# Unread products of constants in the matmul engine's waits of a graph layer and attention kernel

### Which function is being tuned?

```python
x = x + gnn(layernorm(x))         # 625 rows of 512; relu(h_self + sums of relation messages over 10000 edges)
xn = l2norm(layernorm(x)) * gamma                       # then the attention layer
q = (xn @ Wq + bq).reshape(.., 8, 16, 128);  k, v = split(xn @ Wkv + bkv)
w = silu(k @ aw1 + b1) @ aw2 + b2                       # 625 x 100 mixing weights
w = (softmax(w, -1) / s + softmax(w, -2) / L) / 2
kc, vc = w^T k, w^T v                                   # 100 mixed keys and values in each of 8 groups
z = softmax(q kc^T / sqrt(128)) vc                      # 128 heads of 128
h1 = silu(l2norm(z) * g1 @ w1 + b1)
out = x + silu(l2norm(h1) * g2 @ w2 + b2)
```

### What was edited?

A helper `unread` issues a number of float32 products of two constants, the identity as the one operand and a tile of ones as the other, 128 columns each, into the last 128 columns of a PSUM bank whose contents there are not read. It takes no semaphore and raises none. It is called in front of eleven waits of the matmul engine between the message sums and the end of the first unit's turns and values (the call in `turn` has count 0 at the first block); the diff is complete.

```diff
+        def unread(count, bank):
+
+            for _ in range(count):
+                pe.matmul(ps[:, bank, 384:512], ident[:, :], ones[:, :], start=True, stop=True)
+
         pe.wait_ge(S["bself_lo"], 1)
         for b in range(NB):
             pe.matmul(ps[0:RB, b, :], ones_r[:, :], bself_l[:, :], start=False, stop=True).then_inc(S["agg_mm"], 1)
+        unread(22, 5)
 
         pe.wait_ge(S["x1_ready"], NB)
         transpose_rows(1)
...
         mm.then_inc(S["hid_mm"], 1)
+        unread(4, 5)
         pe.wait_ge(S["hid_ready"], 1)
...
         mm.then_inc(S["wt_mm"], 1)
+        unread(5, 5)
         pe.wait_ge(S["wt_ready"], 1)
...
         mm.then_inc(S["wt_t"], 1)
+        unread(7, 5)
         pe.wait_ge(S["wt2_ready"], 1)
...
         mm.then_inc(S["wt_t"], 1)
 
+        unread(13, 6)
         pe.wait_ge(S["w_ready"], 1)
...
+        unread(7, 2)
         pe.wait_ge(S["kf_ready"], 1)
...
             def turn(j):
                 q = NB * v + j
+                if first(v):
+                    unread((0, 5, 9, 4, 11)[j], 7)
                 pe.wait_ge(S["prob_ready"], q + 1)
...
                 if h == 0:
+                    if first(v):
+                        unread(6, 7)
                     pe.wait_ge(S["att_lo"], NB * (v + 1))
```

### Where does the old version spend its time?

One profiled execution on the slowest core, in us unless ns is written; L12 is line 12 of the kernel. 1 busy time (PEld: TensorE's weight loads), 2 busy tenths in 40 slices (PEclk: granted clock), 3 DMA queues, 4 the chain that ended last, 5 costly groups with the idle time before them and its releaser, 6 DMA issues.

```text
span 2112.3 us, 34362 instructions
## 1 busy us (share of the span) xinstructions
PE 2015.6 (95%) x12526; PEld 1890.7 (90%) x12526; DVE 1308.7 (62%) x2437; ACT 720.0 (34%) x1062; POOL 972.4 (46%) x893
## 2 busy tenths in 40 slices
PE   6999999777899999999999999999999999999997
PEld 5877776336899999999999999999999999999995
DVE  5897666764555556665665555666566555566565
ACT  2113343531333333333333333333333333333342
POOL 2565546740444444444444444444444444444444
PEclk9999999769899999999999999999999999999998
DMA  4457766771111211122111121112211112111121
GB/s 153 155 180 248 251 234 178 206 245 57 68 64 65 84 63 63 63 78 88 66 65 63 64 82 63 63 63 77 89 66 64 63 64 83 63 63 63 61 77 42
DMA packets 58408, 208.66 MB, mean 99 GB/s; under 512 B 6988, under 2 KB 11116, under 8 KB 45298
## 3 DMA queue, kind: packets, MB, share of 16 engines
q1 hardware_dynamic: 45074, 164.42, 21.5%
q0 software_dynamic: 13280, 43.53, 6.9%
HBM read 184.83 MB, written 23.09 MB: 98 GB/s over the span
## 4 chain that ended last, share of the span: by engine, by line
PE 78%; DMA 7%; DVE 5%; POOL 1%; ACT 1%; issue 1%; SPq 0%; DVEq 0%; POOLq 0%; ACTq 0%
PE ps L1214 23%; PE ps L1216 22%; PE ps L1215 22%; PE ps L1423 5%; DMA msg<-h_table,row_i 4%; PE ps L1473 3%; DMA brel<-in_b_rel 3%; POOL msg L515 1%; DVE msg_l L792 1%; DMA h_table<-hout 1%; ACT msg_h L601 0%; DVE ht_l L792 0%; DVE w_l L1160 0%; PE ps L1381 0%; PE ps L1290 0%
## 5 line engine op out<-in xcount | busy, mean ns | idle before, releaser
L1214 PE MATMUL ps<-z_h,w_h 128*128 128x314 f32 x2048 | 641.4, 313 | 3.7 <-DVE acc L1067 3.7
L1216 PE MATMUL ps<-z_h,w_l 128*128 128x314 f32 x2048 | 630.4, 308 | 0.0
L1215 PE MATMUL ps<-z_l,w_h 128*128 128x314 f32 x2048 | 627.9, 307 | 0.0
L523 POOL TENSOR_TENSOR w_l<-w_raw,w_h 128x512 fp32r<-128x512 f32 x256 | 335.3, 1337 | 223.2 <-ACT w_h L601 218.9
L1214 PEld LDWEIGHTS ps<-z_h,w_h 128*128 128x128 f32 x2048 | 386.5, 189 | 5.8 <-DVE acc L1067 3.9
L1215 PEld LDWEIGHTS ps<-z_l,w_h 128*128 128x128 f32 x2048 | 387.5, 189 | 0.2
L1216 PEld LDWEIGHTS ps<-z_h,w_l 128*128 128x128 f32 x2048 | 386.0, 188 | 0.0
L554 POOL TENSOR_TENSOR prob<-prob,srec 125x400 f32<-125x400 f32 x160 | 136.5, 853 | 501.4 <-DVE srec L1090 501.4
L1067 DVE TENSOR_TENSOR acc<-acc,ps 128x314 f32<-128x314 f32 x512 | 239.3, 478 | 112.6 <-PE ps L1216 112.2
L693 ACT ACTIVATE prob<-prob 125x400 f32<-125x400 f32 x160 | 86.0, 538 | 526.3 <-DVE prob L1086 526.3
L580 POOL TENSOR_TENSOR zacc<-zacc,zsq 128x628 f32<-128x628 f32 x128 | 197.3, 1542 | 140.9 <-ACT zsq L718 140.9
(11 more groups left out here) (223 smaller groups left out, 3464.7 us busy)
## 6 DMA issues: line engine op xcount, KB each, us to landing
w_raw<-in_wz_w SPq DMA_DIRECT2D x64, 1024.0 KB, 4.8
wq_raw<-in_wq_t SPq DMA_DIRECT2D x32, 1024.0 KB, 6.7
h_table<-hout SPq DMA_DIRECT2D x80, 250.0 KB
wr_raw<-in_w_rel_t SPq DMA_DIRECT2D x68, 256.0 KB, 8.3
brow<-bqk_rows SPq DMA_DIRECT2D x32, 195.3 KB
wkv<-in_w_kv SPq DMA_DIRECT2D x4, 1024.0 KB, 8.2
brel<-in_b_rel SPq DMA_DIRECT2D x16, 250.0 KB
msg<-h_table,row_i POOLq DMA_INDIRECT x166, 5.3
```

Source lines behind the costliest of these rows:

```text
L523: pool.tensor_tensor(w1_l[f][:, h, :], w1_raw[:, h, :], w1_h[f][:, h, :].bitcast(F32), ALU.subtract).then_inc(S["w1_lo"], 1)
L1214: pe.matmul(dst, lh, rh, start=start, stop=False)
L1215: pe.matmul(dst, lh, rl, start=False, stop=False)
L1216: return pe.matmul(dst, ll, rh, start=False, stop=stop)
```

### What were the times without the change?

| what | value |
|---|---|
| time, median of 3 runs | 2115.08 us (2114.57 to 2116.11) |
| profiled execution: its own time, its span | 2114.42 us, 2112.3 us |
| PE (matmul) busy | 2015.6 us, 95% of the span |
| DVE, ACT, POOL busy | 1308.7, 720.0, 972.4 us |
| share of PE in the chain that ended last | 78% |

### What did the forecast say?

The prediction took the matmul engine, busy almost without a gap from the second unit on, to set the time. Savings of 2.9 + 0.2 + 2.0 - 0.2 = 4.9 us took 2115.1 to 2110.2 us, 8 in 10 between 2107.3 and 2113.2.

### Did it help?

About level: a run takes 0.26% less time than it did.

The changed kernel takes 2110.34 us (median of 8 runs, 2108.35 to 2111.91), the kernel before 2115.18 us in the same comparison (8 runs, 2113.83 to 2118.96). The ratio is 0.9974 with a 95% interval of 0.9963 to 0.9985, which is 3.2 to 7.8 us. The profiled execution after took 2110.35 us, with a span of 2108.2 us.

The account below looks back on a forecast made before the run.

Parts of the forecast that it names:

- Mixing products: Products of the mixing weights before the first unit: 40 instructions at full clock take 4.6 us, saving about 2.9 us.
- The transposes of the normed rows: Before the mixing products: 20 transposes finish sooner, but VectorE's low halves follow and end hardly earlier; 0.2 us saved.
- The end of the first unit: Last turn, values and scores of the first unit: faster matmuls there give about 2 us.
- The faster turn less the six fillers behind it: Last turn saves 0.4 us; six unread products before the values outlast the wait for at_l, giving back some 0.8 us.
- The first head: First unit's end: value products issue every about 0.15 us instead of 0.26, saving about 0.7 us in this head.
- the second to fourth: First unit's end: faster value products save about 0.7 us in the second head, as in the first.
- the rest: Behind the second head: GpSimd's sums leave about 0.9 us of what faster values and scores save.
- The misfit of the other fillers: Other waits before the second unit: fillers fit their gaps within 0.1 us; 0.2 us taken off in all.
- The step that failed: Between message sums and second unit: clock rises during the first 22 unread products, then stays at full.
- the limit that the forecast had named for this end: Behind the second head: GpSimd's sums of 1.51 us each leave only about 0.9 us of the saving.
- The rival: Clock does not rise during the fillers, which outlast nearly every wait: about 2122 us; chance of slower 0.05.
- The rest of the forecast: From the second unit on the matmul engine sets the time; bringing that unit forward shortens the whole kernel equally.

### Why the prediction came out right in total, and which step of it failed

The forecast was 2110.2 us and the time is 2110.34. That it came so close is in part luck: the measured gain has an interval of 3.2 to 7.8 us, the stages of the two traces differ by 5.46 us and not by the 4.9 us of the forecast, and the message sums ahead of the change end up to 3.3 us apart from one profile to another.

The main cause is as it was put: without fillers TensorE's granted clock falls to the lower of its two levels, 1.2 GHz, in the short serial stretch, where the engine works in bursts between waits, and products that end a wait then run at half pace. These windows of the kernel before (PE clock behind POOL's count) hold the largest case:

```profile
474.00:476.00 2.00, 0.79 (x5) 0.62 (x5) 0.99 (x3) 0.91 (x2) 0.00 (x0) 1.00 0.33 128
476.00:478.00 2.00, 1.14 (x5) 0.90 (x5) 1.86 (x4) 0.04 (x1) 0.00 (x0) 0.74 0.33 128
...
480.00:482.00 2.00, 1.01 (x5) 1.01 (x5) 0.91 (x2) 0.00 (x0) 0.00 (x0) 0.50 0.05 17
...
486.00:488.00 2.00, 2.00 (x15) 2.00 (x14) 0.00 (x0) 0.00 (x0) 0.00 (x0) 0.70 0.04 8
```

The clock fell at about 477 us, after waits of 0.88, 0.96 and 1.77 us, and the products of the mixing weights, from 480.99 us on, had it at 0.50 for their first six us. With the waits filled, the 40 instructions of the mixing weights took 4.54 us in place of 7.50 (start to start), which alone is 2.96 of the 5.46 us that the trace shows. With the 13 products before them taken out again, the clock fell inside that wait and they took 6.86 us. The Trainium skill, page "TensorE: Matmul & The Clock Gate", section "Part 1: The HAM clock gate", says that the throttled state is the default and that activity releases it. The trace of the changed kernel agrees: the granted clock was 0.50 over the first 4 us of the fillers, 457 to 461 us, and 1.00 from 462 us on.

Term by term:

- Mixing products, forecast 2.9 us: 2.96. The pace was taken from products of the same width at full clock in the same trace (64 in 7.37 us), and it held.
- The transposes of the normed rows, forecast 0.2 us as VectorE follows them: 0.63. They went from 4.09 to 2.38 us, and with ScalarE's high halves now without gaps the next stage began 4.28 us after VectorE's first row operation in place of 4.91. The direction was right, the term was under-sized.
- The end of the first unit, forecast 2 us (its parts add up to 1.9): 1.86 us from the fifth turn to the second unit's first hidden product (17.10 to 15.24 us), but with other parts. The faster turn less the six fillers behind it, forecast as 0.4 us lost, lost 0.16 us: the fillers kept the values waiting 0.65 us past their operand. The first head brought 0.92 us (forecast 0.7), the second to fourth 0.36 (forecast 0.7), the rest 0.74 (forecast 0.9). That these misses nearly cancel in the sum is luck.
- The misfit of the other fillers, forecast as 0.2 us lost: none. A product took 0.24 us and the fifth turn came 46.86 us after the mixing products in place of 46.88.

The step that failed is that the clock would rise in the first 22 products and then stay at full. It rose there, but fell again at 540 us, behind a wait of 2.04 us ahead of the second head's values, in which the change has no filler, so that the second head's values ran for the most part at half clock. This cost little: with 8 unread products in that wait and 6 more before the fourth head's values the clock stayed at 1.00 from 537 to 553 us, and the stretch from the second head's values to the first hidden product took 8.18 us in place of 8.61. There the faster scores ran into a wait of 1.38 us for the low half `z_l`, which comes behind GpSimd's sums of 1.5 us per head, the limit that the forecast had named for this end. What brought the clock down there, and when, is open: in the kernel without the 13 products ahead of the mixing weights the same wait of 2.04 us left it at 1.00, and it fell in the wait behind, of 1.49 us.

The two parts of the change do not add up by themselves. With the fillers ahead of the first unit alone the kernel took 2110.93 us and the stretch 95.46 us, 3.66 less than before; with those inside the first unit alone it took 2115.53 us, no change beside 2115.05, and the stretch 98.46, 0.66 less. Together they brought 5.46. The difference lies mostly at the end of the unit, where the clock came back sooner or later from its fall; the runs do not show what sets that moment.

The rival, that the clock would not rise in the fillers and the kernel would take 2122 us, did not occur: the clock rose with the first 22 in every trace that had them.

The rest of the forecast, that what the second unit gains is the whole kernel's gain, held closely: from the first hidden product to the end it is 1559.8 to 1560.0 us in six different kernels.

### What carries over to other kernels?

Look at the granted clock in short windows wherever the matmul engine waits for others, and count what half pace costs only in the products that end a wait: here 2.96 us came from 40 instructions with nothing beside them, while transposes 1.7 us shorter gave 0.63 and scores at full clock ended in a new wait. A filler should cover the wait directly ahead of such products: with the 13 before the mixing weights left out, the fillers further ahead did not help them (6.86 us in place of 4.54). And it should not outlast the wait: six products ahead of the first head's values made these start 0.65 us behind their operand. Judge a change of some microseconds by the stages of the trace, when an earlier part of the kernel scatters by as much.

### What did the runs show of the hardware that was not expected?

The clock fell behind shorter idleness than expected: behind one wait of 2.04 us in the changed kernel, inside the same wait with the first unit's fillers alone, and, with the 13 products left out, inside a wait of 3.52 us that followed an engine busy almost without a gap. It did not fall each time: with the 13 left out, the wait of 2.04 us passed at 1.00.

Transposes on TensorE gain from the clock as other matmuls do: the four of a turn took 1.04 us with the clock at 0.50 before and 0.61 us with the clock at 1.00 after. They also raised it by themselves. In the kernel before, the engine did nothing from 455.84 to 463.09 us and then only the 20 transposes of the normed rows, and the clock, 0.50 up to 466.5 us, was 1.00 over 467.0 to 467.3 us; the first other product began at 467.31 us. The Trainium skill, page "TensorE: Matmul & The Clock Gate", section "Part 4: PE-mode transpose", says of transposes in that mode that the full clock does not engage for them. The trace differs for these float32 transposes, and the measurement decides.

Six profiles of kernels with the same instructions up to there had the message sums end up to 3.3 us apart (bias products from 453.35 to 456.66 us). The granted clock inside the sums differed too: over 380 to 400 us it was 0.79 in the profile that ended first and 0.50 in the two that ended last. The runs do not show whether that is the cause.
